# Turning the last tile's sum on TensorE, moving the relu of x2 to ScalarE, and a new layout of slots, owners and filler matmuls

**Profiler page.** One profiled execution on the slowest core, in us unless ns is written; L12 is line 12 of the kernel. 1 busy time (PEld: TensorE's weight loads), 2 busy tenths in 40 slices (PEclk: granted clock), 3 DMA queues, 4 the chain that ended last, 5 costly groups with the idle time before them and its releaser, 6 DMA issues.

```text
span 112.7 us, 1647 instructions; the slowest of 8 cores (110.0 to 112.7 us)
## 1 busy us (share of the span) xinstructions
PE 96.9 (86%) x481; PEld 78.4 (70%) x481; DVE 92.5 (82%) x231; ACT 66.6 (59%) x213; POOL 73.7 (65%) x52
## 2 busy tenths in 40 slices
PE   4993249999539999999999999599999999999791
PEld 4781146966237798888688686388988886888690
DVE  3022899969999789799999999999958999999711
ACT  4005312589409484999766799577779968770010
POOL 1788883008987897589869887717938879990000
PEclk9999955799965699999999999999999999999999
DMA  3855699000000000000000006800000000000000
GB/s 35 211 144 169 147 308 281 23 0 0 0 3 15 3 3 3 3 0 0 3 9 0 0 6 145 242 3 0 6 0 3 3 0 0 0 0 0 0 6 0
DMA packets 3389, 4.99 MB, mean 44 GB/s; under 512 B 1123, under 2 KB 2211, under 8 KB 3380
## 3 DMA queue, kind: packets, MB, share of 16 engines
q1 hardware_dynamic: 2740, 4.72, 15.1%
q0 software_dynamic: 640, 0.17, 1.5%
HBM read 4.88 MB, written 0.00 MB: 43 GB/s over the span
## 4 chain that ended last, share of the span: by engine, by line
DVE 44%; PE 35%; issue 8%; DMA 6%; ACT 3%; POOL 3%; DVEq 0%
DVE sums L804 15%; DVE prod L706 11%; PE x_bank L462 8%; DVE x_sum L746 7%; DMA gathered<-table,row_idx 4%; PE y_banks_S L510 3%; PE y_banks_S L511 3%; PE y_banks_S L515 3%; PE y_banks_V L510 3%; DVE prod L715 3%; POOL gathered L362 3%; PE y_banks_V L515 2%; PE y_banks_V L511 2%; PE turn_bank L432 2%; DVE w_lo L290 2%
## 5 line engine op out<-in xcount | busy, mean ns | idle before, releaser
L644 ACT ACTIVATE scaled<-y_banks_S,x 128x128 f32<-128x128 f32 x176 | 48.9, 396 | 5.3 <-PE y_banks_S L515 4.8
L804 DVE SCALAR_TENSOR_TENSOR sums<-y_banks_V,x,sums 128x128 f32<-128x128 f32 x116 | 32.0, 340 | 0.8 <-PE y_banks_V L515 0.7
L362 POOL DMA_INDIRECT gathered<-table,row_idx x20 | 20.6, 1032 | 4.8 <-issue 4.1
L383 POOL TENSOR_TENSOR pool_sum<-scaled 128x1024 f32<-128x1024 f32 (+1 forms) x8 | 18.1, 2264 | 8.5 <-ACT scaled L644 8.4
L510 PE MATMUL y_banks_S<-w_hi,x_hi 128*128 128x512 f32 x45 | 19.6, 435 | 0.3 <-DVE w_lo L290 0.2
L383 POOL TENSOR_TENSOR pool_sum<-pool_sum,scaled 128x1024 f32<-128x1024 f32 (+1 forms) x8 | 15.9, 1983 | 3.8 <-ACT scaled L644 2.8
L511 PE MATMUL y_banks_S<-w_lo,x_hi 128*128 128x512 f32 x45 | 18.2, 404 | 0.0
L515 PE MATMUL y_banks_S<-w_hi,x_lo 128*128 128x512 f32 x45 | 18.0, 401 | 0.0
L706 DVE TENSOR_TENSOR prod<-x 128x546 f32<-128x546 f32 (+1 forms) x16 | 16.4, 1066 | 0.2
L510 PE MATMUL y_banks_V<-w_hi,x_hi 128*128 128x512 f32 (+1 forms) x35 | 14.5, 413 | 1.1 <-DVE sums L804 0.8
L515 PE MATMUL y_banks_V<-w_hi,x_lo 128*128 128x512 f32 (+1 forms) x35 | 13.8, 395 | 0.0
(11 more groups left out here) (73 smaller groups left out, 132.3 us busy)
## 6 DMA issues: line engine op xcount, KB each, us to landing
w_f<-w_t SPq DMA_DIRECT2D x4, 512.0 KB, 6.2
wt<-w_top SPq DMA_DIRECT2D x2, 512.0 KB
w_sum<-w_a SPq DMA_DIRECT2D x1, 448.0 KB, 4.8
w_other<-w_b SPq DMA_DIRECT2D x1, 448.0 KB, 5.7
w_f<-w_t SPq DMA_DIRECT2D x1, 448.0 KB, 7.2
gathered<-table,row_idx POOLq DMA_INDIRECT x20, 3.2
ident_f<-ident SPq DMA_DIRECT2D x1, 64.0 KB, 3.2
b_rows<-b SPq DMA_DIRECT2D x1, 64.0 KB, 6.4
```

Source lines behind the costliest of these rows:

```text
L362: nc.gpsimd.indirect_dma_start(out=gathered[:, n, :], out_offset=None, in_=table, in_offset=bass.IndirectOffsetOnAxis(ap=row_idx[:, n:n + ...
L383: nc.gpsimd.tensor_tensor(to, one, other, ALU.add).then_inc(pool_step, 1)
L644: last = nc.scalar.activation(to[:, f * S:(f + 1) * S], y_bank["S"][n % RING["S"]][:, f * S:(f + 1) * S], ACT.Copy, scale=x0[:, t, first + ...
L804: nc.vector.scalar_tensor_tensor(out=acc, in0=y, scalar=x, in1=b2_rows[:] if start else acc, op0=ALU.mult, op1=ALU.add).then_inc(acc_done, 1)
```

**Old kernel.**

| | before |
|---|---|
| Time, median (lowest to highest) | 114.89 us (114.86 to 117.68) |
| Profiled execution: time / span of the slowest core | 114.53 us / 112.7 us |
| Spans of the 8 cores, mean granted clocks | 110.0 to 112.7 us, 0.939 to 0.985 |
| Busy: PE / DVE / POOL / ACT | 96.9 / 92.5 / 73.7 / 66.6 us |
| Chain that ended last, by engine | DVE 44%, PE 35%, issue 8%, DMA 6%, ACT 3%, POOL 3% |
| DVE prod L706 (2 instructions) for tile 1 / DVE prod L715 for tile 1 | 1.04 us / 0.18 us |
| PE busy in 80 to 90 us / DVE busy in 90 to 100 us | 10.00 of 10 us / 9.96 of 10 us |
| Last matmul of layer 2 issued; last sum of the last tile on DVE ends | 100.71 us; 103.63 us |

**Task.**

```python
e  = stack([tbl_f[ids[:, f]] for f in range(39)], axis=1)        # 512 x 39 x 16
x1 = relu(einsum('bhd,bmd,shm->bsd', e,  e, W1) + b1[:, None])   # s = 128
x2 = relu(einsum('bhd,bmd,shm->bsd', x1, e, W2) + b2[:, None])   # s = 128
z  = concatenate([x1.sum(-1), x2.sum(-1), dense_ctx], axis=1)    # 512 x 272
h  = relu(z @ W_top1 + b_top1)                                   # 512
h  = relu(h @ W_top2 + b_top2)                                   # 256
y  = h @ W_top3
```

**Modification.** The last tile's nine blocks (three of the last S bank, two running sums, four of GpSimd's total) are no longer added by VectorE: nine accumulating matmuls against the identity add and turn them in PSUM, ScalarE takes the relu, and VectorE sums over d. The relus of the other seven tiles go from VectorE to ScalarE. The three kinds of filler matmuls are laid out anew (28 and 4 become 39, 6 and 3 ahead of layer 1; 14 and 3 turns at the end become 3, 2 and 2 matmuls of 512 columns). Half of the first top layer's early matmuls moves ahead of bank 8 of the last tile. GpSimd waits for tile 1's products ahead of its first split of W2. V banks become 37 (from 35), S banks 43 (from 45), and the tables of slots change. Not shown: the new semaphores, and the waits on `fold_step`, which now counts one per fold.

```diff
 BANK = FIELDS_IN_BANK * S
-OWNERS = ["SVSVSSVSVV", "SSVVSSSVVS", "SSVVSSSVVS", "SSVVSSSVVS",
-          "SSVVSSSVVS", "SSVVSSSVVS", "SVSVSVSVSV", "SVSVSVSVSV"]
+OWNERS = ["VVVSVSSSSV", "SSVVSSVVVS", "SVSSVSVSSV", "SVVSVSSVSS", "SSSVSSVVVS", "VVSVVSSSSV", "SSVVVVSSSV", "VVSSVVSSVS"]
 LAST_IN_FOLD = 1
...
 HELD_FROM = 1
-POOL_FIRST = [("rows", 0), ("rows", 1), ("rows", 2), ("w2", 0), ("rows", 3),
+POOL_FIRST = [("rows", 0), ("rows", 1), ("rows", 2), ("products", 1), ("w2", 0), ("rows", 3),
               ("w2", 3), ("w2", 4), ("rows", 4)]
-W2_LOW_AT = {1: 0, 2: 1}
-W2_HIGH_AT = {3: 0, 4: 0}
+W2_LOW_AT = {1: 0, 2: 0}
+W2_HIGH_AT = {3: 1, 4: 1}
...
 BEFORE = -1
-PREPARED_AT = {
-    2: {"x0": [-1], "product": [-1], "turn": [-1, 3], "high": [0, 2], "low": [0, 1]},
-    3: {"x0": [1], "product": [1], "turn": [7, 11], "high": [4, 9], "low": [4, 10]},
-    4: {"x0": [11], "product": [13], "turn": [16, 21], "high": [16, 20], "low": [16, 19]},
-    5: {"x0": [19], "product": [20], "turn": [26, 31], "high": [26, 27], "low": [26, 28]},
-    6: {"x0": [31], "product": [33], "turn": [36, 40], "high": [35, 37], "low": [36, 39]},
-    7: {"x0": [40], "product": [40], "turn": [46, 50], "high": [45, 47], "low": [46, 48]},
-}
-LAYER1_AT = {1: [12, 13, 13, 14, 14], 2: [31, 32, 32, 33, 34], 3: [51, 52, 53, 54, 56]}
-X1_AT, X1_LO_AT, X1_COPY_AT = {1: 14, 2: 34, 3: 55}, {1: 15, 2: 35, 3: 55}, {1: 18, 2: 36, 3: 59}
-P1_AT = [4, 26, 45, 64]
-FOLD_AT = [14, 26, 36, 46, 58, 66, 76]
-SUM_AT = [24, 45, 47, 67, 67, 78]
-WARM_UP, WARM_ON = 28, 4
-WARM_LAST, WARM_P2 = 14, 3
+PREPARED_AT = {2: {"x0": [-1], "product": [-1], "turn": [0, 2], "high": [1, 3], "low": [0, 0]}, 3: {"x0": [1], "product": [1], "turn": [7, 13], "high": [7, 10], "low": [3, 10]}, 4: {"x0": [8], "product": [16], "turn": [17, 21], "high": [19, 22], "low": [17, 19]}, 5: {"x0": [19], "product": [23], "turn": [26, 30], "high": [27, 29], "low": [26, 29]}, 6: {"x0": [30], "product": [34], "turn": [36, 41], "high": [36, 39], "low": [36, 43]}, 7: {"x0": [40], "product": [43], "turn": [43, 48], "high": [42, 48], "low": [44, 50]}}
+LAYER1_AT = {1: [9, 14, 15, 16, 16], 2: [31, 31, 34, 35, 36], 3: [47, 50, 51, 51, 54]}
+X1_AT = {1: 17, 2: 38, 3: 51}
+X1_LO_AT = {1: 16, 2: 37, 3: 56}
+X1_COPY_AT = {1: 22, 2: 38, 3: 59}
+P1_AT = [8, 46, 57, 62]
+FOLD_AT = [17, 26, 35, 50, 54, 69, 75]
+RELU_AT = [20, 35, 40, 53, 69, 73, 79]
+SUM_AT = [25, 41, 46, 69, 73, 77, 79]
+H1_AT = 78
+WARM_UP, WARM_ON, WARM_L1 = 39, 6, 3
+WARM_SUM, WARM_H1, WARM_H2 = 3, 2, 2
 def fields_of(bank, short=0):
...
     LAST = TILES - 1
+    EARLY = LAST * TILE_ROWS
     owner = OWNERS
-    short = [owner[t].index("V") if t < LAST else owner[t].rindex("V") for t in range(TILES)]
+    short = [owner[t].index("V") if t < LAST else owner[t].rindex("S") for t in range(TILES)]
     banks_of = {o: [owner[t].count(o) for t in range(TILES)] for o in "VS"}
...
         p2_bank = x1_bank[:, UNIT_COLS:UNIT_COLS + B]
+        last_bank = x1_bank[:, 0:P]
         v_banks, s_banks = sum(banks_of["V"]), sum(banks_of["S"])
...
                     gather_tile(n)
+                elif step == "products":
+                    pool.wait_ge(product_done, (n + 1) * PRODUCTS)
                 else:
...
             def sum_over_d(t):
-                pe.wait_ge(fold_step, 2 * (t + 1))
-                at = SUM_AT[t] if t < len(SUM_AT) else TILES * BANKS
-                read = 1 + sum(parts[0] < at for parts in LAYER1_AT.values())
-                assert not any(parts[0] < at <= parts[-1] for parts in LAYER1_AT.values())
+                pe.wait_ge(x2_done, t + 1)
+                at = SUM_AT[t]
+                read = 1 + sum(parts[-1] <= at for parts in LAYER1_AT.values())
+                assert not any(parts[0] <= at < parts[-1] for parts in LAYER1_AT.values())
                 pe.wait_ge(x1_done, read)
...
                             sum_over_d(other)
+                    if slot == H1_AT:
+                        h1_early(0)
                     if t == 0 and bank % W2_CHUNK_BANKS == 0:
...
                 return h1_bank[i // (T1 // 2)][:, i % (T1 // 2) * B:(i % (T1 // 2) + 1) * B]
-            def keep_warm(bank, count):
+            def h1_early(half):
+                pe.wait_ge(top_in, 16 * TOP_DMAS)
+                pe.wait_ge(p1_done, UNITS)
+                if half == 0:
+                    pe.wait_ge(pair_lo_done, TILES * len(PIECES))
+                else:
+                    pe.wait_ge(acc_done, accs_by(v_banks - RING["V"]))
+                for i in range(half * T1 // 2, (half + 1) * T1 // 2):
+                    units = slice(i * P, (i + 1) * P)
+                    nc.tensor.matmul(h1_block(i), wt1[:, 0, units], p1_t[:], start=(i % (T1 // 2) == 0), stop=False,
+                                     skip_group_check=True)
+                    nc.tensor.matmul(h1_block(i), wt1_ctx[:, units], ctx_sb[:], start=False, stop=False,
+                                     skip_group_check=True)
+            def sum_last():
+                every = sums[LAST % 2]
+                accs = [every[:, i, :] for i in range(V_SUMS)]
+                total = [every[:, i, :] for i in range(TOTAL.start, TOTAL.stop)]
+                ends = [every[:, i, :] for i in range(LAST_BANKS.start, LAST_BANKS.stop - SHORT)]
+                blocks = ends + accs + total
+                pe.wait_ge(p2_done, 1)
+                for i, block in enumerate(blocks):
+                    if i < len(ends):
+                        pe.wait_ge(last_scaled, i + 1)
+                    if i == len(ends):
+                        pe.wait_ge(acc_done, accs_until(TILES))
+                    if i == len(ends) + len(accs):
+                        pe.wait_ge(pool_step, pool_until(TILES))
+                    last = nc.tensor.matmul(last_bank, block, ident_f[:], start=(i == 0), stop=(i == len(blocks) - 1))
+                last.then_inc(x2_full, 1)
+            def stay_warm(bank, count):
                 for _ in range(count):
-                    nc.tensor.transpose(bank[:, 0:P], ident_f[:], ident_f[:])
+                    nc.tensor.matmul(bank, w2_hi[:, 0:P], w2_hi[:, 0:BANK], start=True, stop=True)
             def warm_up(count):
...
             turn(1, 1)
+            warm_up(WARM_L1)
             pe.wait_ge(w1_hi_done, 1)
...
                 tile(t)
-            pe.wait_ge(top_in, 16 * TOP_DMAS)
-            pe.wait_ge(p1_done, UNITS)
-            pe.wait_ge(pair_lo_done, TILES * len(PIECES))
-            pe.wait_ge(acc_done, accs_by(v_banks - RING["V"]))
-            for i in range(T1):
-                units = slice(i * P, (i + 1) * P)
-                nc.tensor.matmul(h1_block(i), wt1[:, 0, units], p1_t[:], start=(i % (T1 // 2) == 0), stop=False,
-                                 skip_group_check=True)
-                nc.tensor.matmul(h1_block(i), wt1_ctx[:, units], ctx_sb[:], start=False, stop=False,
-                                 skip_group_check=True)
-            for t in range(len(SUM_AT), LAST):
-                sum_over_d(t)
-            keep_warm(x1_bank, WARM_LAST)
-            sum_over_d(LAST)
-            pe.wait_ge(scaled_done, s_banks)
-            keep_warm(row_bank, WARM_P2)
-            pe.wait_ge(p2_done, 1)
+            h1_early(1)
+            sum_last()
+            pe.wait_ge(scaled_done, s_banks - LAST_IN_FOLD)
+            pe.wait_ge(last_scaled, FIELDS_IN_BANK - SHORT)
+            stay_warm(row_bank, WARM_SUM)
+            pe.wait_ge(p2_done, 2)
             for i in range(T1):
...
                     last.then_inc(h1_full, 1)
+            stay_warm(row_bank, WARM_H1)
             for half, done in enumerate((h1_act_done, h1_dve_done)):
...
                         last.then_inc(h2_full, 1)
+            stay_warm(row_bank, WARM_H2)
             pe.wait_ge(h2_act_done, 1)
...
                 nc.scalar.activation(x1[u % 2][:], x1_bank[:, 0:UNIT_COLS], ACT.Relu).then_inc(x1_done, 1)
+            def relu_x2(t):
+                act.wait_ge(fold_step, t + 1)
+                after(act, p2_full, t - X2_RING + 1)
+                nc.scalar.activation(x2[t % X2_RING][:], x2_sum[t % 2][:], ACT.Relu).then_inc(x2_done, 1)
             def tile(t):
...
                         copy_x1(0)
+                    if slot in RELU_AT:
+                        relu_x2(RELU_AT.index(slot))
                     if owner[t][bank] != "S":
...
                             ACT.Copy, scale=x0[:, t, first + f:first + f + 1])
-                    last.then_inc(scaled_done, 1)
+                        if n == s_banks - 1:
+                            last.then_inc(last_scaled, 1)
+                    if n < s_banks - 1:
+                        last.then_inc(scaled_done, 1)
             act.wait_ge(w1_done, 1)
...
                 tile(t)
+            act.wait_ge(x2_full, 1)
+            nc.scalar.activation(x2[LAST % X2_RING][:], last_bank, ACT.Relu).then_inc(x2_done, 1)
             act.wait_ge(h1_full, 1)
...
```

(30 more changed lines are left out.)

**After the run.** Faster: a run takes 4.9% less time than it did.

The changed kernel takes 109.44 us (median of 10 runs, 108.91 to 109.95); the kernel before takes 114.98 us in the same comparison. The ratio is 0.9513, with a 95% interval of 0.9478 to 0.9547: faster by 4.9%. The profiled execution took 110.02 us. In some runs of every kernel the cores of one half of the chip are slower, by some per cent: the ratios given here are of the other runs alone, the medians of all.

The account below looks back on a forecast made before the run. VectorE and TensorE nearly always busy from 40 us to the last fold, so layer 2's start, stalls before 40 us and the tail set the end; 2.5 + 1.5 + 0 + 0.6 = 4.6 us gives 110.3 us, range 107.0 to 113.4.

Parts of the forecast that it names:

- The start: Before layer 2: tile 0's small product free of GpSimd's W2 split, plus more filler holding the clock; together 2.5 us gained.
- Slots 0 to 10: Early layer 2: tile 3's products no longer over GpSimd's splits, less TensorE idle and half clock; 1.5 us gained.
- The opposite case: Slot 4: waiting for tile 2's halves idles TensorE some 3 us, halves its clock, cancels early gains; near 115.5 us.
- The middle: Between early slots and tail: seven relus leave VectorE, two V banks of about 1.1 us each come; no gain.
- The tail: Last running sum to first matmul needing p2: 3.4 to 2.5 us; nil if TensorE is behind; counted 0.6 us.

**Why the prediction was right in time and sign, and wrong in its parts.**

**The main cause.** Products and relus of VectorE were held until a running GpSimd instruction had ended: 12.1 to 13.6 us per core before, 1.2 us after. With nothing added to the kernel before but waits that keep GpSimd off VectorE's products, and with old tables, relus and fillers, TensorE started layer 2 of tile 2 at 42.9 us and of tile 3 at 52.4 us, where the change has them (43.1 and 52.4), against 45.5 and 55.2 before. That is 2.8 of the 4.9 us that the cores gained, 2.6 of it before a third wait, set too early, came in, and it shows the cause up to there. For the rest the relus count most: with seven relus put back on VectorE the changed kernel took 115.2 us instead of 109.44. Written as reductions, which GpSimd does not hold, they cost 1.9 us less (113.35 us), though each takes 0.43 us instead of 0.23.

The sum of the holds is not the time. With the relus alone moved to ScalarE the kernel before kept products held by 11.3 to 12.9 us per core, and its median core still ended 2.4 us earlier in the trace; the slowest core's time hardly moved (114.38 us). With the new tables alone the holds fell to 6.2 to 10.8 us, and the last bank came no earlier.

The Trainium skill, SBUF — State Buffer, section "Who interferes with whom", says that a VectorE instruction with two SBUF inputs contends with a GpSimd instruction that reads SBUF, that one in a 2-port mode, as `tensor_scalar` may be, contends too and the one that issues second is blocked for the whole instruction, and that `tensor_reduce` never contends on trn2. The traces agree: a product of 0.18 us took 3.08 beside an add, a relu 2.09, and the reductions kept 0.43.

**Point by point.**

- *The start, forecast at 2.5 us.* The mechanism held: the small product no longer met the split of W2, the clock stayed full, and layer 1 began 2.6 us earlier. But layer 2 began only 1.0 us earlier. The step that failed is the one from layer 1 to layer 2, which was taken to keep its length: by the medians it took 4.9 us instead of 3.3. On most cores TensorE waited 0.6 us for the low half of W1, 0.4 for the last high half of the pairs and 0.5 for ScalarE's x1. The first of these is new, and of the same kind: GpSimd's split of W2, put off until the products were done, now runs beside VectorE's split of W1, which takes 1.75 us instead of 0.96. On core 0, the slowest, TensorE waited another 1.7 us instead of the 0.5, for tile 2's products, whose rows landed 7.9 us after the gather was issued. The fillers' share was small: with them put back the kernel took 110.12 us.
- *Slots 0 to 10, forecast at 1.5 us.* Tile 0 took 11.6 us instead of 12.6: 1.0 us. The mechanism was right; tile 3's products took 1.8 us where they had taken 5.1, TensorE's 2.9 us of idle time and the half clock behind it were gone. The opposite case, that TensorE would stall some 3 us for tile 2's halves and lose its clock, came half true: it waited 1.8 and 0.9 us there, and the granted clock stayed at 1.00.
- *The middle, forecast at nothing.* From tile 1 to tile 7 it was 56.9 us before and 54.3 after (by the medians): 2.6 us, the largest part. The failed step is that seven relus leave, two V banks come and nothing is gained. It priced a relu at its unheld length, and took no account of the holds that the trace before already showed there: 1.0 us on a relu, and products of 3.3, 1.8 and 2.2 us where tile 1's took 1.0. The same reason had been used for tiles 0 and 3 and was not followed further down the trace. The relus moved alone, with the old tables, made this stretch 55.4 us: 1.5 of the 2.6 us, in one trace.
- *The tail, forecast at 0.6 us.* From tile 7's start to the end it was 19.5 us before and 19.2 after: 0.3 us. The failed step is the way from the last running sum to the first matmul by p2, forecast to fall from 3.4 us to 2.5: it was 3.7 us, on all eight cores. TensorE came to the nine blocks only 0.8 us after the last running sum, being behind with its early matmuls, as the forecast had feared, and then all nine still lay ahead of it, 2.28 us and not 1.5. What was gained lies ahead of that: VectorE's last running sum ended 9.5 us behind tile 7's start instead of 10.3. With the last fold put back on VectorE the way from the last bank to the first matmul by p2 was 0.5 us longer. The top layers, with fillers between them, take 6.0 us instead of 5.7.

Together 1.0 + 1.0 + 2.6 + 0.3 = 4.9 us on the median core where 4.6 were forecast. That the sum came so near is luck: three terms were too high by 2.3 us together, and the one set at nothing was too low by 2.6. The 5.5 us of the measured time are the slowest core's. Part of them may be the half clock, which in the trace before differed from core to core (means of 0.939 to 0.985) and in the one after is nowhere.

**What stays open.** Of the 5.8 us that the relus on VectorE put back, 1.9 went when they were written in the form that isn't held, and 1.6 to 2.0 are a product that they shifted into a GpSimd add; the rest, about 2 us, is VectorE's own time in its place in the order, or holds that no run parted from it. That keeping GpSimd off the products of tiles 5 to 7 alone would give the middle's gain was not shown, as the waits set for it came too early and cost 3 us in tile 3 alone. The tables by themselves did not help: with them alone the kernel before took 118.9 us or more. That their worth lies in placing products where no add runs is argued from the trace of the changed kernel and not shown by a run of its own.

**What to carry to other kernels.**

Compare each VectorE instruction with the shortest of its shape before pricing any change: time lost behind GpSimd stands inside the busy time, shows as no wait, and here was 13 of 92 us. Look at what moves relative to GpSimd, not only at how much work moves: seven relus of 0.23 us cost 5.8 us, and moved a product of 0.18 us into a hold of 2.9. A wait that keeps GpSimd off one instruction can put it onto another, as here from a product onto the split of W1. What must overlap GpSimd should be of a form that isn't held or on ScalarE: the reductions weren't, and neither were the sums that read one operand from PSUM, which took 0.33 to 0.35 us in all 928 instances of the kernel before; a wait on GpSimd helps only if the add it delays isn't needed soon, which the timeline tells.

**What the runs showed of the hardware that was not expected.**

- A held instruction ends a fixed time after GpSimd's, 0.12 to 0.14 us less than its own unheld length: 0.59 us for 546 elements, 0.26 for 234, 0.05 for the 24 and 0.08 for the relu of 128, within 0.02 us in all 384 holds of the eleven traces.
- A product can be caught before GpSimd's add is recorded as running: with the relus put back, one issued at 49.20, 0.18 us long by itself, was held until an add recorded from 49.80 on had ended. Of the 384 holds 34 began up to 0.6 us ahead of the record, each while GpSimd was issuing a gather just before. What caught them there is open.
- The one that starts first is not held. VectorE's split of W2, started 0.36 us ahead of GpSimd's, took its usual 1.22 us, and GpSimd's took 3.10 us where it took 2.36 behind a wait for VectorE's products. GpSimd's adds of 1,024 columns took 2.4 us with and without a partner that they held.
- TensorE's clock stayed at 1.00 through idle times of 1.8 and 0.9 us between 24 and 29 us in the changed kernel; in the kernel before it was at 0.50 behind an idle time of 2.9 us.
